# A fused attention and graph block on TensorE: the first five steps in a new order on four engines, the first Q product in another PSUM bank

**Profile.** How to read it: one execution, slowest core, us unless ns; L and a number is a source line. 1 busy time by engine, 2 the same in 40 slices (tenths; PEclk the granted TensorE clock), 3 DMA queues, 4 the chain that set the end, 5 groups by cost and what they waited for, 6 DMA issues and landing times.

```text
span 453.2 us, 14883 instructions
## 1 busy us (share of the span) xinstructions
PE 424.8 (94%) x4824; PEld 388.5 (86%) x4824; DVE 396.3 (87%) x1957; ACT 397.9 (88%) x1542; POOL 362.4 (80%) x458
## 2 busy tenths in 40 slices
PE   7678999999999999999999999999999999998743
PEld 7467999999999999999999999999999999997633
DVE  2689999999999999999999999999999999999872
ACT  3488999999999999999999999999999999999731
POOL 4457988888888888888888888888888888887632
PEclk9999999999999999999999999999999999999985
DMA  7411112211222122122221221222211111000000
GB/s 243 152 48 48 49 50 72 65 55 59 72 72 68 46 67 65 56 70 63 72 72 48 59 72 49 70 61 71 72 51 57 48 49 48 14 25 26 25 25 35
DMA packets 24688, 27.96 MB, mean 62 GB/s; under 512 B 2210, under 2 KB 20516, under 8 KB 24612
## 3 DMA queue, kind: packets, MB, share of 16 engines
q1 hardware_dynamic: 24612, 27.01, 19.4%
HBM read 18.61 MB, written 8.39 MB: 60 GB/s over the span
## 4 chain that ended last, share of the span: by engine, by line
PE 85%; DVE 7%; ACT 3%; POOL 2%; issue 2%; POOLq 0%; DVEq 0%
PE v_bank L539 22%; PE kq_bank L539 18%; PE w_bank L539 9%; PE s_bank L567 8%; PE oy_bank L585 7%; PE oy_bank L604 6%; PE v_bank L575 6%; PE kq_bank L575 6%; PE w_bank L595 2%; DVE s_bank L410 1%; ACT probs L272 1%; PE w_bank L533 1%; POOL tu_rstd L221 1%; POOL probs L196 1%; DVE neg_max L410 1%
## 5 line engine op out<-in xcount | busy, mean ns | idle before, releaser
L272 ACT ACTIVATE probs<-s_bank,neg_max 128x128 f32<-128x128 f32 x512 | 185.8, 387 | 0.3 <-DVE neg_max L410 0.3
L196 POOL TENSOR_TENSOR probs<-probs,row_inv 128x512 f32<-128x512 f32 x128 | 132.4, 1045 | 31.5 <-DVE row_inv L418 29.2
L410 DVE CUSTOM_DVE_ANT_0 s_bank<-s_bank,block_add 128x128 f32<-128x128 f32 x512 | 132.4, 308 | 0.1
L272 ACT ACTIVATION_READ_ACCUMULATOR probs<-s_bank,neg_max 128x1 f32 x512 | 116.9, 228 | 0.0
L410 DVE DVE_READ_ACCUMULATOR2_ANT neg_max<- 128x1 f32 x512 | 70.1, 137 | 0.0
L221 POOL TENSOR_TENSOR tu_rstd<-tu_mv,minus_half 128x2 f32<-128x2 f32 x66 | 46.6, 707 | 25.8 <-DVE tu_mv L469 25.6
L455 DVE TENSOR_SCALAR x<-t_sb,tu_mv,tu_rstd 128x256 f32<-128x256 f32 x64 | 49.7, 777 | 16.1 <-POOL tu_rstd L221 16.1
L228 POOL TENSOR_TENSOR o_rstd<-o_mv,minus_half 128x1 f32<-128x1 f32 x64 | 35.7, 558 | 24.2 <-DVE o_mv L434 24.2
L539 PE MATMUL kq_bank<-xt_hi,wqkv_hi 128*128 128x256 f32 x256 | 52.2, 286 | 2.0 <-ACT probs_t L289 1.3
L539 PE MATMUL kq_bank<-xt_hi,wqkv_lo 128*128 128x256 f32 x256 | 51.4, 282 | 0.0
L539 PE MATMUL kq_bank<-xt_lo,wqkv_hi 128*128 128x256 f32 x256 | 51.1, 282 | 0.0
(11 more groups left out here) (87 smaller groups left out, 1201.3 us busy)
## 6 DMA issues: line engine op xcount, KB each, us to landing
xt_in<-in_x_cols SPq DMA_DIRECT2D x32, 256.0 KB, 2.7
x_in<-in_x SPq DMA_DIRECT2D x32, 256.0 KB, 2.9
result<-out_sb SPq DMA_DIRECT2D x64, 128.0 KB, 1.7
wqkv<-in_L_gnn_w_qkv SPq DMA_DIRECT2D x3, 256.0 KB, 4.4
wproj<-in_L_gnn_w_proj SPq DMA_DIRECT2D x1, 256.0 KB, 4.8
wgnn<-in_L_gnn_weight SPq DMA_DIRECT2D x1, 256.0 KB, 6.0
beta_b<-in_L_gnn_ln_beta SPq DMA_DIRECT2D x1, 128.0 KB, 4.6
gamma_b<-in_L_gnn_ln_gamma SPq DMA_DIRECT2D x1, 128.0 KB, 4.9
```

What stands on the lines that cost most here:

```text
L196: nc.gpsimd.tensor_tensor(p, p, row_inv[:, b % SR, 2 * i:2 * i + 2, :, None].to_broadcast([128, 2, KC, N]), ALU.mult).then_inc(normed[i], 1)
L272: last = nc.scalar.activation(probs[:, b % PR, j, c], s_bank[j][:, c * N:c * N + N], ACT.Exp, bias=neg_max[:, b % SR, j, c:c + 1], scale=- ...
L410: last = nc.vector.tensor_tensor_reduce(out=s, in0=s, in1=block_add[:], scale=-SCALE, scalar=HUGE, op0=ALU.add, op1=ALU.min, accum_out=neg ...
```

**Starting point.**

| | before |
|---|---|
| time, median of 3 runs | 455.02 us (454.44 to 455.54) |
| the profiled execution's own time | 454.97 us |
| its span in the trace | 453.2 us |
| PE busy | 424.8 us (94%) |
| ACT busy | 397.9 us (88%) |
| DVE busy | 396.3 us (87%) |
| POOL busy | 362.4 us (80%) |
| PE's share of the chain that ended last | 85% |

**Computes.**

```python
def attention(x, w_qkv, w_proj, b_proj, gamma, beta, adj):     # x: (64, 128, 256), H = 8
    qkv = (x @ w_qkv).reshape(b, n, 3, H, hd).transpose(2, 0, 3, 1, 4)
    q, k, v = qkv[0], qkv[1], qkv[2]
    attn = jnp.einsum('bhnd,bhmd->bhnm', q, k) * hd ** -0.5
    attn = jax.nn.softmax(jnp.where(adj == 0, -jnp.inf, attn), axis=-1)
    o = jnp.einsum('bhnm,bhmd->bhnd', attn, v).transpose(0, 2, 1, 3).reshape(b, n, d)
    o = o @ w_proj + b_proj
    return o + layernorm(o) * gamma + beta

x = layernorm(x + attention(x, ...))
x = layernorm(x + einsum('nm,bmd->bnd', adj, x) @ weight + bias)
```

**Patch.** The loops of PE, DVE, ACT and POOL now run from step 5 to step 61, with the calls and the order that they had in these steps. What stood ahead of step 5 is written out call by call in a new order on all four engines; what stands behind step 61 is written out in the order that it had. The first Q product goes to oy_bank, in place of kq_bank, and is evicted from there, so it no longer waits for K's eviction. K and Q products are numbered from 0 (K of pair 0, Q of pair 0, K of pair 1, ...) in place of by step. The centering of the weights is cut into single calls (center_w_proj(c), center_b_gnn, center_w_gnn(c)), and make_mask, proj_low_part, gnn_low_part, proj_high_part, gnn_high_part, x_t_high and x_t_low hold what stood in the loops or in split_x_t. SyncE keeps its transfers and their order. Removed loops and the end are left out of the diff.

```diff
@@ gpsimd @@
-            for t in range(FIRST, LAST):
...
-                    tu_power(t - 3)
+            x_t_high(0)
+            x_t_low(0)
+            add_beta(0)
+            x_t_high(1)
+            add_beta(1)
+            x_t_low(1)
+            x_t_high(2)
+            x_t_low(2)
+            normalise_probs(0, 0)
+            normalise_probs(1, 0)
+            x_t_high(3)
+            add_beta(2)
+            add_beta(3)
+            add_beta(4)
+            normalise_probs(0, 1)
+            normalise_probs(1, 1)
+            x_t_low(3)
+            normalise_probs(0, 2)
+            o_power(0)
+            add_beta(5)
+            normalise_probs(1, 2)
+            normalise_probs(0, 3)
+            x_t_high(4)
+            o_power(1)
+            tu_power(0)
+            normalise_probs(1, 3)
+            normalise_probs(0, 4)
+            bias_x1(0)
+            tu_power(1)
+            for t in range(5, B - 2):
+                add_beta(t + 1)
+                o_power(t - 3)
+                if t % 2 == 0 and (t + 4) // 2 < PAIRS:
+                    x_t_high((t + 4) // 2)
+                if t % 2 == 1 and (t + 3) // 2 < PAIRS:
+                    x_t_low((t + 3) // 2)
+                bias_x1(t - 4)
+                normalise_probs(1, t - 1)
+                normalise_probs(0, t)
+                tu_power(t - 3)
...
@@ scalar @@
-            def evict_k_or_q(t):
-                act.wait_ge(kq_done, kq_count(t))
-                dest = (k_t, q_t)[t % 2]
-                nc.scalar.activation(dest[:, pair_of(t) % PR], kq_bank[:].rearrange("p (c b n) -> p c b n", c=KC, b=2),
+            def evict_k_or_q(u):
+                act.wait_ge(kq_done, u + 1)
+                dest = (k_t, q_t)[u % 2]
+                nc.scalar.activation(dest[:, u // 2 % PR], (kq_bank, oy_bank)[u == 1][:].rearrange("p (c b n) -> p c b n", c=KC, b=2),
                                      ACT.Copy).then_inc(kq_made, 1)
...
+            def proj_high_part():
+                act.wait_ge(centered, 2)
+                high_part(wproj_hi[:], wproj_c[:])
+            def gnn_high_part():
+                act.wait_ge(centered, 6)
+                high_part(wgnn_hi[:], wgnn_c[:])
             weights_high_part(1, wk_in)
             weights_high_part(0, wq_in)
-            for t in range(FIRST, LAST):
...
+            weights_high_part(2, wv_in)
+            evict_k_or_q(0)
+            evict_k_or_q(1)
+            evict_values(0)
+            proj_high_part()
+            exps(1, 0)
+            evict_values(1)
+            exps(0, 0)
+            exps(3, 0)
+            exps(2, 0)
+            evict_k_or_q(2)
+            evict_values(2)
+            evict_probs(0, kq_bank, 0)
+            evict_values(3)
+            exps(2, 1)
+            exps(3, 1)
+            evict_probs(1, v_bank, 0)
+            exps(0, 1)
+            exps(1, 1)
+            evict_k_or_q(3)
+            o_high_part(0)
+            evict_values(4)
+            exps(0, 2)
+            evict_probs(0, kq_bank, 1)
+            exps(1, 2)
+            exps(3, 2)
+            exps(2, 2)
+            evict_probs(1, v_bank, 1)
+            evict_k_or_q(4)
+            o_factor(0)
+            exps(3, 3)
+            evict_probs(0, kq_bank, 2)
+            evict_values(5)
+            o_high_part(1)
+            exps(1, 3)
+            exps(0, 3)
+            evict_probs(1, v_bank, 2)
+            exps(2, 3)
+            evict_k_or_q(5)
+            o_high_part(2)
+            gnn_high_part()
+            o_factor(1)
+            evict_probs(0, kq_bank, 3)
+            exps(0, 4)
+            exps(1, 4)
+            evict_values(6)
+            exps(2, 4)
+            y_high_part(0)
+            evict_k_or_q(6)
+            exps(3, 4)
+            evict_probs(1, v_bank, 3)
+            for t in range(5, B - 2):
+                if t >= 6:
...
@@ vector @@
+            dve.wait_ge(raw_set, 7)
             weights_low_part(1, 1)
+            make_mask()
             weights_low_part(2, 0)
-            dve.wait_ge(adj_in, 16)
-            nc.vector.tensor_scalar(block_add[:], adj_sb[:], 0.0, BLOCKED, ALU.is_equal, ALU.mult).then_inc(mask_made, 1)
-            dve.wait_ge(mask_made, 1)
-            dve.wait_ge(raw_set, 7)
-            for t in range(FIRST, LAST):
...
+            weights_low_part(3, 2)
+            center_w_proj(0)
+            center_w_proj(1)
+            mask_and_min(1, 0)
+            mask_and_min(0, 0)
+            mask_and_min(3, 0)
+            mask_and_min(2, 0)
+            invert_sums(0, 0)
+            proj_low_part()
+            invert_sums(1, 0)
+            mask_and_min(0, 1)
+            mask_and_min(2, 1)
+            mask_and_min(3, 1)
+            mask_and_min(1, 1)
+            center_biases()
+            invert_sums(0, 1)
+            invert_sums(1, 1)
+            mask_and_min(0, 2)
+            o_low_part(0)
+            mask_and_min(1, 2)
+            mask_and_min(3, 2)
+            mask_and_min(2, 2)
+            o_statistics(0)
+            invert_sums(0, 2)
+            center_b_gnn()
+            o_aggregate(0)
+            invert_sums(1, 2)
+            mask_and_min(3, 3)
+            mask_and_min(1, 3)
+            mask_and_min(2, 3)
+            scale_o(0)
+            mask_and_min(0, 3)
+            add_x(0)
+            o_low_part(1)
+            center_w_gnn(0)
+            invert_sums(0, 3)
+            center_w_gnn(1)
+            o_statistics(1)
+            invert_sums(1, 3)
+            o_aggregate(1)
+            t_statistics(0)
+            o_low_part(2)
+            t_aggregate(0)
+            mask_and_min(0, 4)
+            mask_and_min(1, 4)
+            scale_o(1)
+            normalise_t(0)
+            mask_and_min(2, 4)
+            mask_and_min(3, 4)
+            invert_sums(0, 4)
+            add_x(1)
+            gnn_low_part()
+            t_statistics(1)
+            t_aggregate(1)
+            y_low_part(0)
+            for t in range(5, B - 2):
...
@@ tensor @@
-            def k_or_q(t, m):
-                p = pair_of(t)
-                if t < 0:
-                    pe.wait_ge(lo_made, t + 3)
+            def k_or_q(u, m):
+                p = u // 2
+                if u < 2:
+                    pe.wait_ge(lo_made, u + 1)
                 pe.wait_ge(xt_lo_made, p + 1)
-                first = (D, 0)[t % 2] + 128 * m
-                return product(kq_bank[:, 2 * N * m:2 * N * m + 2 * N],
+                first = (D, 0)[u % 2] + 128 * m
+                return product((kq_bank, oy_bank)[u == 1][:, 2 * N * m:2 * N * m + 2 * N],
                                [lambda c, w=w: w[:, c, first:first + 128] for w in (wqkv_hi, wqkv_lo)],
                                [lambda c, xt=xt: xt[:, p % XR, c].rearrange("p b n -> p (b n)") for xt in (xt_hi, xt_lo)])
...
-            for t in range(FIRST, LAST):
...
+            k_or_q(0, 0)
+            k_or_q(0, 1).then_inc(kq_done, 1)
+            k_or_q(1, 0)
+            k_or_q(1, 1).then_inc(kq_done, 1)
+            values_of(0)
+            scores_of(0)
+            pe.wait_ge(v_made, 1)
+            values_of(1)
+            pe.wait_ge(kq_made, 1)
+            k_or_q(2, 0)
+            pe.wait_ge(v_made, 2)
+            values_of(2)
+            k_or_q(2, 1).then_inc(kq_done, 1)
+            scores_of(1)
+            pe.wait_ge(kq_made, 3)
+            transpose_probs(0, kq_bank, 0)
+            pe.wait_ge(v_made, 3)
+            values_of(3)
+            pe.wait_ge(pt_made[0], 1)
+            k_or_q(3, 0)
+            pe.wait_ge(v_made, 4)
+            transpose_probs(1, v_bank, 0)
+            k_or_q(3, 1).then_inc(kq_done, 1)
+            pe.wait_ge(pt_made[1], 1)
+            values_of(4)
+            pe.wait_ge(kq_made, 2)
+            attend(0)
+            scores_of(2)
+            pe.wait_ge(kq_made, 4)
+            transpose_probs(0, kq_bank, 1)
+            project(0)
+            pe.wait_ge(pt_made[0], 2)
+            k_or_q(4, 0)
+            pe.wait_ge(v_made, 5)
+            transpose_probs(1, v_bank, 1)
+            k_or_q(4, 1).then_inc(kq_done, 1)
+            scores_of(3)
+            pe.wait_ge(ot_lo_made, 1)
+            attend(1)
+            pe.wait_ge(kq_made, 5)
+            transpose_probs(0, kq_bank, 2)
+            pe.wait_ge(pt_made[1], 2)
+            values_of(5)
+            pe.wait_ge(pt_made[0], 3)
+            k_or_q(5, 0)
+            pe.wait_ge(v_made, 6)
+            transpose_probs(1, v_bank, 2)
+            k_or_q(5, 1).then_inc(kq_done, 1)
+            pe.wait_ge(t_made, 1)
+            project(1)
+            pe.wait_ge(ot_lo_made, 2)
+            attend(2)
+            scores_of(4)
+            pe.wait_ge(kq_made, 6)
+            transpose_probs(0, kq_bank, 3)
+            pe.wait_ge(pt_made[1], 3)
+            values_of(6)
+            pe.wait_ge(pt_made[0], 4)
+            k_or_q(6, 0)
+            pe.wait_ge(ot_lo_made, 3)
+            aggregate(0)
+            k_or_q(6, 1).then_inc(kq_done, 1)
```

(291 more changed lines are left out.)

154 lines of the change are left out of this document (1 added, 153 removed).

**Predicted.** PE was taken as the bound, busy throughout from step 5 on, so only its idle time ahead could be won: 5.7 + 1.0 = 6.7 us, and 455.0 - 6.7 = 448.3 us, range 446.3 to 451.2.

**After the run.** New time over old: 0.985, so faster.

| | before | after |
|---|---|---|
| time, median | 455.28 us (454.44 to 456.57, 4 runs) | 448.83 us (448.11 to 449.52, 4 runs) |
| ratio, 95% interval | | 0.985 (0.983 to 0.987) |
| span of the profiled execution | 453.2 us | 446.3 us |
| PE busy | 424.8 us | 424.2 us |

The kernel became 1.5% faster with the same work. The windows of the kernel after, cut at its scores of step 1 and of step 5, answer to the earlier trace rows; the third line is step 5, the fourth runs from step 5 to the last 53.2 us (columns as there: stretch, length, busy us of PE, PEld, DVE, ACT, POOL, clock).

The account below looks back on a forecast made before the run.

Parts of the forecast that it names:

- 6.7 us of PE's idle time ahead of step 5: Ahead of step 5: the forecast gain, 5.7 + 1.0 us, out of a ceiling of 9.95 us of PE idle time.
- Behind step 5 everything moves as a block: From step 5 on: PE is busy throughout in the old order, so everything behind 47.3 us only shifts together.
- Scores of step 1 at 14.9, 5.7 us earlier: First stretch on PE: these scores go ahead of the first transpose, at about 14.9 in place of 20.62.
- Mask and exponentials: Step 0 on DVE and ACT: the mask starts at about 11.0 us, the exponentials at 11.6.
- the first transposes: Step 0 on PE: the first transpose of probabilities comes at 15.7 us, 4.4 us earlier.
- 1.0 us more up to step 5: Second stretch, scores of step 1 to step 5: only 1.0 us more counted, as the steps depend on each other.
- DVE's centering between the masks holds the second stretch: Second stretch: DVE is busy 23.89 of 26.68 us; about 5 us of its centering would move ahead of 20.62.
- Q's own bank: Start of the kernel: Q no longer waits for K's eviction; no separate size was given.
- strongest danger: Start: an in-order engine stalls at a call moved forward, giving 456 us; chance of a slower kernel 0.02.

**Why the prediction was right, and where two of its terms missed.**

The forecast was 448.3 us, from 6.7 us of PE's idle time ahead of step 5; measured were 448.83 us against 455.28, 6.45 us less. The kernel is bound by PE, which after the change has no more than 0.24 us of idle time from step 5 to 393 us. What the change did was to fill the start: between 6.17 us, where its first product started, and step 5 PE was idle for 9.95 us, and it is now idle for 3.28 us there. That is the main cause. Up to the scores of step 1 the 5.43 us of idle time were waits for POOL's scaled probabilities (1.92), for evictions by ACT (0.69 of K, 0.69 of Q, 0.94 of V) and for the low part of the V weights from DVE (1.19); what is left is one wait for POOL, 1.48 us. From there to step 5 the 4.52 us were 2.22 for scaled probabilities, 1.31 for evictions of transposed probabilities and 0.99 for DVE to read the attention's projection; of 1.80 us left, 0.59 are for scaled probabilities. The larger part of the gain lies ahead of the scores of step 1. With the new order up to these scores alone, and the old one behind them, the kernel took 450.2 us, 5.1 us less than the kernel before, of 6.45 us for the whole change (in the traces, at the scores of step 63, 5.68 us of 6.87). With the old order up to there and the new one behind, the gain was 0.4% of the time (interval 0.1 to 0.6%).

Step by step:

- *Behind step 5 everything moves as a block.* Nearly: the lead over the kernel before was 7.46 us at the scores of step 5, 6.87 at those of step 6, and 6.87 at step 63. Step 5 itself took 7.12 us for 6.53, which gives 0.59 us back. DVE enters it late: the low part of the graph weights, 1.43 us, starts at 37.88, less than 2 us ahead of the scores of step 5 at 39.77, and PE then waits 0.24 us for the low part of the attention output before it aggregates. With the old order in steps 2 to 4, step 5 took 6.54 us. Which call of the new order causes it was not isolated.
- *Scores of step 1 at 14.9, 5.7 us earlier.* Measured 15.65, 4.97 us earlier: this term was 0.7 us too large. Mask and exponentials came nearly as forecast (11.18 and 11.82 for 11.0 and 11.6), but the first transposes at 16.68 for 15.7. The step that failed took no account of POOL's order: it stands 4.44 us for beta's transfer until 9.93, ahead of the second x_t, so that its low part is ready at 13.19, where it was at 11.55 before, and PE waits 1.48 us for it. But this wait hid others. With beta's additions behind that split PE's wait was gone, and the distance from the scores of step 0 to those of step 63 shrank by only 0.08 us: DVE's scalings of the projection weights took 0.96 and 0.84 us in place of 0.35 and 0.47, with POOL now at work beside them, ACT stood 1.52 us for them, and PE waited 1.27 us for the V eviction behind.
- *1.0 us more up to step 5.* Measured 7.46 - 4.97 = 2.49 us, less the 0.59 us that step 5 gives back, 1.90. The term was too small by half; with the first one too large by 0.7, the sum, 4.97 + 2.49 - 0.59 = 6.87 us, came out near 6.7 partly by errors that cancel, which was luck.
- *DVE's centering between the masks holds the second stretch.* The forecast had about 5 us of DVE's centering go ahead of 20.62 and free this stretch. DVE's busy time in the stretch fell by 2.5 us, from 23.89 to 21.36; the centering of the graph weights and of their bias still lies in it (from 25.83 to 33.28), and so does their low part (37.88). Nor does this work take an early start back: behind the new first stretch the old second stretch took 26.21 us, for 26.61. Which engine's order shortens the stretch was not isolated.
- *What makes the start short.* Undone one at a time: putting the exponentials back behind two V evictions cost 1.6 us in the trace and 2.8 us by the median time. Putting the V weights' split back behind the evictions of K and Q cost 1.4 us in the two executions with the highest mean clock and 4.4 us in a trace where the granted clock fell to 0.50. Putting the scores of step 1 back behind the first transposes cost 0.4 us in the trace and 1.5 us by the median. Q's own bank, which the forecast counted in, was worth nothing: with Q back in the first bank the kernel took 448.6 us, since PE waits for POOL right behind it. The smaller figures add to 3.4 us of the roughly 5 that the start gives; single costs need not add up, and the rest was not isolated.

The forecast's strongest danger, an engine stalled at a call moved forward, did happen on POOL, though at the first addition of beta and not at the third x_t; the gain from taking that stall away was within the spread of the times (448.28 us, 447.69 to 449.76, for 448.83).

**What to carry to other kernels.**

In a software pipeline like this one, with in-order engines and a bound engine that is busy in every steady step, time is to be had in the fill (the steps ahead of the first full one): add up the bound engine's idle time ahead of the first full step, which is the ceiling, and follow the first long chain (here mask, exponentials, scaling, transpose) through every engine, looking for calls that stand ahead of it in the queue and are not needed yet. A wait that ends is not yet time won: here a second PSUM bank took away a wait of 0.69 us and gave nothing, since PE waited for POOL right behind it, and taking the wait for beta away gave nothing, since DVE, ACT and then PE waited elsewhere. A one-time preparation just ahead of the first full step can go with a slower step (7.12 us for 6.53). And before a few tenths of a microsecond between two traces are put down to an edit, look at a point that the edit cannot reach: here such a point, the scores of step 0, moved by up to 0.73 us.

**What the runs showed of the hardware.**

The granted clock of TensorE can fall in the start, and then an idle gap costs more than its length. With the V weights' split put late, PE was busy 0.21 us of the 2 us from 10 to 12, and the grant, 1.00 (2.4 GHz) up to 12, was 0.50 (1.2 GHz) from 14 to 20 us; pairs of products then started 0.43 us apart in place of 0.24, which cost 1.33 us up to the scores of step 1. It does not follow surely from the gaps. With the exponentials put late PE was busy 1.18, 1.23 and 1.17 us of the three 2 us stretches from 12 to 18, and the grant stayed at 1.00; in the kernel before it stayed at 1.00 too, though PE was hardly busy from 18 to 20:

```profile
16.00:18.00 2.00, 2.00 (x18) 1.94 (x17) 0.00 (x0) 1.25 (x7) 0.00 (x0) 1.00 0.32 119
18.00:20.00 2.00, 0.14 (x2) 0.00 (x0) 1.30 (x5) 2.00 (x12) 1.12 (x2) 1.00 0.00 0
```

And with the old order up to the scores of step 1 and the new one behind, PE was busy 1.31, 1.31 and 1.29 us of the stretches from 8 to 14, and the grant was 0.50 from 14 to 20. The Trainium skill, "TensorE: Matmul & The Clock Gate", section "What's actually happening", says that the two levels are all there are and that the gate goes by how busy PE has been recently; the traces agree on the two levels, 0.50 and 1.00. On the second point they show only that one fall came behind a stretch with little work, and that another such stretch, in the kernel before, had no fall behind it.

The kernel before took 454.3 to 458.1 us over 24 executions beside the experiments; those with a mean clock of 0.984 or more took 454.3 to 455.0, those of 0.972 or less 457.5 to 458.1. No trace shows one of the latter. That the fall lies in the start there too is an inference: the kernel with the old order up to the scores of step 1 has nearly the same start, and its trace shows such a fall. The mean clock alone does not tell, since the grant falls at the end of every kernel too, and not always at the same point. With Q back in the first bank the traced execution had a mean clock of 0.978 with no fall in the first 400 us; it was at 0.50 from 430 on, and the end behind the scores of step 63 took 33.3 us of span for 32.4 in the kernel after, where the grant was 0.50 from 435 on. The kernel after took 448.1 to 449.5 us, in four executions only.

DVE's scaling of one half of the projection weights (128x256 float32) took 0.35 us in the kernel after, while POOL stood, and 0.96 and 1.37 us in two of the others, while POOL was at work. No run isolates the two.
